# Eight chunks of 2, 2, 4, 4, 4, 16, 16, 16 rows, one fp32 pair, spreads by transposes, an earlier load of the flag

## The diff under test

The similarity is taken in eight chunks instead of ten, the last three of 16 rows (four pieces each). Their second piece is added row by row on GpSimd, the third and the fourth on VectorE. One pair is multiplied in fp32 instead of two. GpSimd no longer waits for low parts and folded sums between its additions. In the graph stage the summed flags are read and loaded into a register between the replacing steps, and the branch is decided before the wait for the keeping steps; the product that sums the flags stands one product earlier on TensorE. In the layers, the two factors of a group are spread by transposes of a broadcast column instead of fp32 products with a matrix of ones or twos, and the diagonal matrix that the latter needed is gone.

```diff
--- before.py
+++ after.py
@@ -24,7 +24,7 @@
 
 
 
-CHUNKS = [2, 2, 4] + [8] * 7
+CHUNKS = [2, 2, 4, 4, 4, 16, 16, 16]
 RING_ROWS = 32
 FIRST_ROW = [sum(CHUNKS[:k]) for k in range(len(CHUNKS) + 1)]
 FIRST_PAIR = [r // 2 for r in FIRST_ROW]
@@ -36,34 +36,32 @@
 FIRST_LOADS = 2
 PIECES = [(k, i) for k, rows in enumerate(CHUNKS) for i in range(max(rows // PIECE, 1))]
 SQ_SLOTS, PAIR_SLOTS = 5, 4
-DIRECT = 2
+DIRECT = 1
 TAIL_PAIRS = 2
 
 
 
 
-SIM_TENSOR = ("warm20 reduce0 reduce1 ml0 expand0 ml1 ml2 expand1 reduce2 ml3 expand2 gram0 gram1 reduce3 gram2 "
-              "expand3 gram3 gram4 reduce4 gram5 gram6 expand4 reduce5 gram7 expand5 gram8 gram9 reduce6 gram10 "
-              "gram11 expand6 gram12 gram13 reduce7 gram14 gram15 expand7 gram16 gram17 reduce8 gram18 gram19 "
-              "expand8 gram20 gram21 reduce9 gram22 gram23 expand9 gram24 gram25 gram26 gram27 gram28 gram29")
-SIM_SCALAR = ("square0 square1 wl0 root0 wl1 widen0 wl2 root1 wl3 widen1 square2 square3.0 root2 widen2 mlhi0 mlhi1 "
-              "mlhi2 mlhi3 square3.1 hi2 hi3 square4.0 square4.1 root3 widen3 square5.0 hi4 square5.1 hi5 square6.0 "
-              "root4 hi6 hi7 widen4 square6.1 hi8 root5 hi9 widen5 square7.0 hi10 hi11 square7.1 hi12 hi13 "
-              "square8.0 root6 hi14 widen6 hi15 square8.1 hi16 hi17 square9.0 root7 hi18 widen7 hi19 square9.1 hi20 "
-              "hi21 root8 hi22 widen8 vh0 vh1 hi23 hi24 hi25 root9 hi26 widen9 hi27 vh2 vh3 hi28 hi29 oh0 oh1 hi30 "
-              "oh2 oh3 hi31 gh0 gh1 gh2 gh3 exps")
-SIM_VECTOR = ("one1 invert0 wlow0 wlow1 invert1 wlow2 wlow3 scale0 two2 scale1 invert2 scale2 scale3 add3.1 two3 "
-              "one3 lo2 lo3 invert3 add4.1 scale4 scale5 lo4 two4 one4 lo5 scale6 scale7 invert4 lo6 two5 one5 lo7 "
-              "scale8 scale9 invert5 scale10 scale11 lo8 lo9 two6 one6 scale12 scale13 lo10 lo11 scale14 scale15 "
-              "invert6 lo12 lo13 two7 one7 scale16 scale17 lo14 lo15 scale18 scale19 invert7 lo16 lo17 two8 one8 "
-              "scale20 scale21 lo18 lo19 scale22 scale23 invert8 lo20 lo21 two9 one9 scale24 scale25 lo22 lo23 "
-              "scale26 scale27 invert9 lo24 lo25 scale28 scale29 lo26 lo27 scale30 scale31 lo28 lo29 lo30 lo31 ol0 "
-              "ol1 ol2 ol3 gates")
+SIM_TENSOR = ("warm20 reduce0 reduce1 ml0 expand0 ml1 ml2 ml3 expand1 reduce2 gram0 expand2 reduce3 gram1 reduce4 "
+              "expand3 gram2 expand4 gram3 gram4 gram5 reduce5 expand5 gram6 gram7 gram8 gram9 gram10 gram11 gram12 "
+              "reduce6 gram13 expand6 gram14 gram15 gram16 gram17 gram18 gram19 reduce7 gram20 expand7 gram21 "
+              "gram22 gram23 gram24 gram25 gram26 gram27 gram28 gram29")
+SIM_SCALAR = ("square0 square1 wl0 wl1 root0 widen0 wl2 wl3 root1 square2 widen1 mlhi0 mlhi1 mlhi2 mlhi3 square3 "
+              "root2 hi1 widen2 square4 root3 hi2 hi3 square5.0 widen3 root4 square5.1 widen4 hi4 square5.2 hi5 "
+              "square5.3 hi6 hi7 square6.0 root5 widen5 hi8 hi9 square6.1 square6.2 hi10 hi11 hi12 square6.3 "
+              "square7.0 hi13 hi14 root6 hi15 widen6 square7.1 hi16 hi17 square7.2 hi18 square7.3 hi19 hi20 root7 "
+              "hi21 widen7 hi22 oh0 oh1 hi23 hi24 oh2 hi25 hi26 vh0 oh3 hi27 hi28 hi29 hi30 vh1 gh0 gh1 vh2 gh2 "
+              "exps hi31 gh3 vh3")
+SIM_VECTOR = ("one1 wlow0 wlow1 invert0 scale0 wlow2 wlow3 invert1 two2 scale1 invert2 two3 lo1 one3 scale2 scale3 "
+              "two4 one4 invert3 lo2 invert4 lo3 scale4 scale5 scale6 scale7 lo4 add5.2 lo5 add5.3 two5 one5 lo6 "
+              "invert5 lo7 scale8 scale9 lo8 lo9 scale10 scale11 scale12 scale13 lo10 scale14 lo11 add6.2 lo12 "
+              "add6.3 two6 one6 lo13 scale15 invert6 lo14 lo15 scale16 scale17 scale18 lo16 scale19 lo17 add7.2 "
+              "lo18 lo19 add7.3 scale20 two7 one7 lo20 scale21 scale22 invert7 lo21 scale23 lo22 scale24 scale25 "
+              "lo23 lo24 scale26 lo25 ol0 ol1 scale27 scale28 lo26 lo27 scale29 ol2 lo28 scale30 lo29 scale31 lo30 "
+              "lo31 gates ol3")
 SUMMED_BY_TENSOR = (0, 2)
-SIM_POOL = ("low4 row5.1.0 row5.1.1 row5.1.2 row5.1.3 row6.1.0 row6.1.1 row6.1.2 row6.1.3 folded6 row7.1.0 "
-            "row7.1.1 low11 row7.1.2 row7.1.3 folded7 row8.1.0 row8.1.1 low15 row8.1.2 row8.1.3 folded8 row9.1.0 "
-            "row9.1.1 low19 row9.1.2 row9.1.3 low21 vl0 vl1 low23 vl2 vl3 low25 mls0 mls1 low27 mls2 mls3 low31 "
-            "gl0 gl1 gl2 gl3")
+SIM_POOL = ("row5.1.0 row5.1.1 row5.1.2 row5.1.3 row6.1.0 row6.1.1 row6.1.2 row6.1.3 row7.1.0 row7.1.1 row7.1.2 "
+            "row7.1.3 vl0 vl1 gl0 gl1 vl2 vl3 mls0 gl2 mls1 mls2 gl3 mls3")
 
 
 
@@ -163,7 +161,7 @@
         small["at"] += (size + 31) // 32 * 32
         assert small["at"] <= x_ring, name
 
-    for name in ("ident", "ones", "twos", "adj", "mask"):
+    for name in ("ident", "ones", "adj", "mask"):
         put(name, [P, P])
     put("ident_b", [P, P], BF16)
     put("self_b", [P, P], BF16)
@@ -191,6 +189,7 @@
             put(f"sq_{m}{g}", [P, GROUP])
             put(f"row_{m}{g}", [P, 4, GROUP])
         put(f"norm{g}", [P, 3, GROUP])
+        put(f"twice{g}", [P, GROUP])
 
 
     at("x_ring", x_ring, [P, RING_ROWS, N])
@@ -246,7 +245,7 @@
         free += 2 * FOUR
     at("zz_next", free, [P, GROUP, 2, P])
     free += FOUR // 2
-    for name in ("on_diag_l0", "on_diag_g0", "on_diag_l1", "on_diag_g1", "d_norm", "k_mat"):
+    for name in ("on_diag_l0", "on_diag_g0", "on_diag_l1", "on_diag_g1", "k_mat"):
         at(name, free, [P, GROUP, P])
         free += ROW
     assert free <= xn
@@ -279,7 +278,7 @@
 
 
 CONSTANTS = 5 + len(set(CHUNKS))
-FILLED = CONSTANTS + 5 + COUNTS
+FILLED = CONSTANTS + 4 + COUNTS
 
 
 def make_constants(nc, pool, c, cleared, filled):
@@ -303,7 +302,6 @@
     pool.wait_ge(filled, CONSTANTS - 2)
     nc.gpsimd.tensor_copy(c["ident_b"][:], c["ident"][:]).then_inc(filled, 1)
     nc.gpsimd.tensor_scalar(c["self_b"][:], c["ident"][:], SELF, None, ALU.mult).then_inc(filled, 1)
-    nc.gpsimd.memset(c["twos"][:], 2.0).then_inc(filled, 1)
     nc.gpsimd.iota(c["rank2"][:], pattern=[[2, 8]], base=SIGNS_AT_TOPK, channel_multiplier=0,
                    allow_small_or_imprecise_dtypes=True).then_inc(filled, 1)
     nc.gpsimd.memset(c["thr"][:, 0, :], FIRST_THRESHOLD).then_inc(filled, 1)
@@ -511,14 +509,8 @@
             nc.gpsimd.tensor_tensor(c["ml_lo"][:, t, cols], c["raw_ml"][:, t, cols], c["ml_hi"][:, t, cols].bitcast(F32),
                                     ALU.subtract).then_inc(ml_split, 1)
 
-        def after_one(k):
-            pool.wait_ge(*vector_done("one", k))
-
-        def after_low(u):
-            pool.wait_ge(lo_ready, u - DIRECT + 1)
-
         make_constants(nc, pool, c, cleared, filled)
-        run(SIM_POOL, {"low": after_low, "folded": after_one, "row": row, "mls": ml_part, "vl": v_part, "gl": g_part})
+        run(SIM_POOL, {"row": row, "mls": ml_part, "vl": v_part, "gl": g_part})
 
     @block.vector
     def _(dve):
@@ -721,13 +713,13 @@
 POOL_PARTS = [("vo", 0), ("vo", 1), ("vo", 2), ("vo", 3), ("xw", 4), ("xw", 5), ("xw", 6), ("xw", 7)]
 OWN_PARTS = [("xw", 0), ("xw", 1), ("xw", 2), ("xw", 3), ("mg", 3), ("mg", 2), ("mg", 1), ("mg", 0)]
 GRAPH_TENSOR = ("product0 product1 product2 product3 product4 product5 product6 product7 product8 product9 product10 "
-                "product11 flags product12 product13 degrees0 degrees1 degrees2 degrees3 product14 product15 "
+                "flags product11 product12 product13 degrees0 degrees1 degrees2 degrees3 product14 product15 "
                 "mix0 mix1 spread mix2 mix3")
 GRAPH_SCALAR = ("rows0 rows1 rows2 rows3 count0.0 count0.1 count1.0 count1.1 full0 count2.0 count2.1 full1 count3.0 "
                 "count3.1 last2 last3 last0 last1 full2 full3 own0 own1 own2 own3 full4 full5 full6 full7 own4 own5 "
                 "root graph0 graph1 graph2 graph3 own6 own7 column")
 GRAPH_VECTOR = ("high0 high1 part0 part1 high2 high3 late0 late1 late2 late3 count0 count1 count2 count3 "
-                "left2 left3 top2 top3 left0 left1 top0 top1 raise replace2 replace3 replace0 replace1 flags "
+                "left2 left3 top2 top3 left0 left1 top0 top1 raise replace2 replace3 flags load replace0 replace1 "
                 "keep2 keep3 keep0 keep1 branch own0 own1 own2 own3 own4 own5 roots graph0 graph1 graph2 graph3 own6 own7")
 
 
@@ -1114,17 +1106,22 @@
             with nc.allow_low_precision(reason="a sum of small whole numbers"):
                 nc.vector.tensor_reduce(c["any_bad"][:], flag_bank[:, 0:44], AX, ALU.add).then_inc(bad_known, 1)
 
+        verdict = []
+
+        def load_verdict():
+            dve.wait_ge(bad_known, 1)
+            verdict.append(dve.value_load(c["any_bad"][0:1, 0:1], min_val=0, max_val=P * 44))
+
         def branch():
-            dve.wait_ge(bad_known, 1)
+            with dve.If(verdict[0] > 0):
+                select_slowly()
+
             dve.wait_ge(kept, NT)
```

(43 more changed lines are left out.)

## The program it belongs to

```python
x = layernorm(x + L0(x, adj, bias));  x = layernorm(x + L1(x, ...))       # x: (64, 128, 512)

# L0: xn = x as (512, 64, 128)
x_norm   = xn / max(norm(xn, axis=-1), 1e-12)
mean_sim = einsum('nbl,mbl->nm', x_norm, x_norm) / 64
A   = the k = 153 largest of each row of mean_sim without the own one, elsewhere 0
deg = A.sum(0);  dinv = where(deg > 0, rsqrt(deg), 0)
out = einsum('sd,sbl->dbl', dinv[:, None] * A * dinv, xn @ adj) + bias

# L1: h is (64, 128, 512)
z_l, z_g, v = h @ W_lang.T, h @ W_grav.T, h @ W_V.T
zn  = z_l / max(norm(z_l), 1e-8);  A_l = max(zn @ zn.T, 0) * not_eye
d2  = max(sq + sq.T - 2 z_g @ z_g.T, 0);  A_g = exp(-d2 / (2 sigma^2)) * not_eye
K   = w_l * row_stochastic(A_l * mask) + (1 - w_l) * row_stochastic(A_g * mask)
out = (K @ v) @ W_O.T
```

## The kernel as it stood

| what | value |
|---|---|
| device time, median of 3 runs | 294.04 us (293.88 to 294.15) |
| the profiled execution | 295.88 us, its slowest core's span 293.9 us |
| spans of the eight cores | 284.6 to 293.9 us |
| PE busy, of the span | 277.3 us (94%) |
| DVE busy, of the span | 218.6 us (74%) |
| ACT, POOL busy | 158.3 us, 83.8 us |
| 36 to 60 us: PE, DVE busy | 22.44, 21.61 of 24 us |
| 60 to 90 us: PE, DVE busy | 26.99, 28.08 of 30 us |
| 90 to 120 us: PE, DVE busy | 30.00, 27.25 of 30 us |
| 171 to 173 us: PE busy | 0.54 of 2 us |
| granted TensorE clock, 175 to 185 us | 0.50 on core 5, 1.00 on core 2 |

### Its profile

One profiled execution on the slowest core, in us unless ns is written; L12 is line 12 of the kernel. 1 busy time (PEld: TensorE's weight loads), 2 busy tenths in 40 slices (PEclk: granted clock), 3 DMA queues, 4 the chain that ended last, 5 costly groups with the idle time before them and its releaser, 6 DMA issues.

```text
span 293.9 us, 4126 instructions; the slowest of 8 cores (284.6 to 293.9 us)
## 1 busy us (share of the span) xinstructions
PE 277.3 (94%) x1502; PEld 237.2 (81%) x1502; DVE 218.6 (74%) x368; ACT 158.3 (54%) x261; POOL 83.8 (28%) x87
## 2 busy tenths in 40 slices
PE   8899998959999999999999979998999999999991
PEld 3799888748898889889888979886888988887870
DVE  0546789899899999798799944139897275687984
ACT  3658576594666363458389714003566133737764
POOL 4000009625181940598205590000000020121310
PEclk9989889998999999988999985799999999999997
DMA  6999993487693004220000000004000000000033
GB/s 148 299 283 284 265 342 118 128 192 220 166 334 94 0 3 141 59 88 0 0 4 0 0 4 0 0 0 112 33 1 0 2 0 0 3 0 0 2 144 143
DMA packets 10246, 26.56 MB, mean 90 GB/s; under 512 B 1392, under 2 KB 1520, under 8 KB 10224
## 3 DMA queue, kind: packets, MB, share of 16 engines
q1 hardware_dynamic: 10224, 26.29, 30.2%
HBM read 24.18 MB, written 2.10 MB: 89 GB/s over the span
## 4 chain that ended last, share of the span: by engine, by line
PE 79%; DVE 10%; issue 5%; DMA 3%; ACT 1%; DVEq 0%; ACTq 0%; SPq 0%
PE bank L662 18%; PE bank L669 9%; PE bank L1282 8%; PE bank L1280 8%; PE bank L1281 8%; PE bank L823 5%; PE bank L617 3%; DMA raw_l<-in_L_gnn_W_lang 3%; PE bank L681 3%; PE bank L813 2%; PE bank L666 2%; PE bank L782 2%; DVE xn L563 2%; PE bank L640 2%; DVE stats L1606 2%
## 5 line engine op out<-in xcount | busy, mean ns | idle before, releaser
L662 PE MATMUL bank<-xn_lo,xn_hi 128*128 128x512 f32 x240 | 92.6, 415 | 3.6 <-DVE xn_lo L569 3.6
L669 PE MATMUL bank<-xn_hi 128*128 128x256 f32 x240 | 69.1, 288 | 0.0
L662 PEld LDWEIGHTS bank<-xn_lo,xn_hi 128*128 128x128 f32 x240 | 47.6, 198 | 12.1 <-DVE xn_lo L569 4.6
L446 ACT ACTIVATE xn_hi<-xn 128x1024 fp32r<-128x1024 f32 x30 | 31.6, 1062 | 38.7 <-PE bank L669 31.7
L493 POOL TENSOR_TENSOR sq<-sq 128x512 f32<-128x512 f32 x20 | 32.1, 1634 | 65.5 <-ACT sq L422 56.6
L669 PEld LDWEIGHTS bank<-xn_hi 128*128 128x128 f32 x240 | 47.7, 199 | 2.6
L563 DVE TENSOR_TENSOR xn<-x_ring,bank 128x1024 f32<-128x1024 f32 x32 | 37.6, 1212 | 10.0 <-PE bank L648 10.0
L569 DVE TENSOR_TENSOR xn_lo<-xn,xn_hi 128x1024 fp32r<-128x1024 f32 x30 | 41.7, 1425 | 0.9 <-ACT xn_hi L446 0.9
L422 ACT ACTIVATE sq<-x_ring 128x2048 f32<-128x2048 f32 (+1 forms) x17 | 30.8, 1810 | 9.5 <-DMA x_ring<-in_x 8.2
L1558 POOL TENSOR_TENSOR on_diag_g<-raw_o,ident 128x512 f32<-128x512 f32 x1 | 1.8, 1793 | 59.4 <-ACT raw_o L1438 59.4
L666 PE MATMUL bank<-xn_hi 128*128 128x256 f32 x60 | 17.2, 287 | 0.0
(11 more groups left out here) (256 smaller groups left out, 661.2 us busy)
## 6 DMA issues: line engine op xcount, KB each, us to landing
x_ring<-in_x SPq DMA_DIRECT2D x32, 512.0 KB, 11.1
x_sb<-in_x_own SPq DMA_DIRECT2D x8, 256.0 KB, 7.0
out<-raw_o SPq DMA_DIRECT2D x8, 256.0 KB, 2.1
raw_l<-in_L_gnn_W_lang SPq DMA_DIRECT2D x4, 256.0 KB, 9.2
raw_v<-in_L_gnn_W_V SPq DMA_DIRECT2D x1, 1024.0 KB, 8.6
raw_o<-in_L_gnn_W_O SPq DMA_DIRECT2D x1, 1024.0 KB, 10.9
raw_g<-in_L_gnn_W_grav SPq DMA_DIRECT2D x1, 1024.0 KB, 5.1
x_next<-in_x_own SPq DMA_DIRECT2D x4, 256.0 KB, 3.6
```

The lines of the kernel that those rows point to most:

```text
L446: nc.scalar.activation(xn_hi[:, s, :, :], xn[:, s, :, :], ACT.Copy).then_inc(hi_ready, 1)
L662: nc.tensor.matmul(banks[t][:], left, xn_lo[:, s, j, :], start=first and (t > 0 or DIRECT == 0), stop=last_row and t > 0, skip_group_check ...
L669: return nc.tensor.matmul(hh(banks, t).rearrange("p (m n) -> p m n", n=P), left, blocks[:, a:b + 1:b - a, :], start=False, stop=last_row, ...
```

## A guess before measuring

TensorE was taken to bound the kernel where the change acts; its terms summed to -7.5 us, less 1.5 us given back as waits from added VectorE work, leaving -6: 288.0 us, range 283.5 to 292.5 us.

## On the chip

The edit saved 2.6% of the run time.

| what | before | after |
|---|---|---|
| device time, median (4 runs each) | 293.96 us (293.09 to 294.15) | 286.03 us (285.23 to 286.69) |
| ratio, 95% interval | | 0.9735 (0.9702 to 0.9767) |
| profiled execution, its slowest core's span | 295.88, 293.9 us | 286.69, 284.7 us |
| spans of the eight cores | 284.6 to 293.9 us | 279.9 to 284.7 us |
| mean granted clock, by core | 0.935 to 0.987 | 0.945 to 0.963 |

A forecast was written before the change was run, and what follows sets the result against it.

The forecast's parts named there:

- The load: Before the first degree product: earlier value load and branch cut about 2 us, TensorE idle for about 1.5, so -1.5 us.
- the clock was left to the range: Behind the gap before the degree products: closing it might keep the clock up where it fell to 0.50; range only.
- The one fp32 pair turned into a split one: Similarity stage, TensorE: a direct fp32 pair at 4.85 us becomes a split one at 3.07 us, -1.8 us.
- Two reduces and two expands fewer: Similarity stage, TensorE: two reduces at 0.79 us and two expands at 0.44 us drop out, -2.5 us.
- 1.5 us of new waits: Similarity stage: VectorE was 90% busy in the first two thirds, so the stage gives back 1.5 us of waits.
- The spreads by transposes: Layers, TensorE: four fp32 spreads of 0.86 us each become four transposes each, 0.44 us like an expand, -1.7 us.
- VectorE's work: Similarity stage: six whole-piece additions for two, +9.1 us, one more low part, less two folding rounds; about +7 us.
- the strongest way to the slower side: 16-row chunks make VectorE bound the whole similarity stage; 7 us more against 3.2 saved, 297.8 us; slower overall given 0.09.

## Looking back

### Why the prediction came out near, and where it was wrong

The forecast was 288.0 us by a sum of -6 us; the kernel took 286.03 us against 293.96 us. The direction and the range held, but no term of the sum measured as it was priced: two that were counted too small made up for two that brought next to nothing. That the sum came within 2 us is in part luck.

The main cause is in two parts, each shown by a run. First, the flag's value is loaded between the replacing steps, so that TensorE does not stand still before the degree products and keeps its clock there: put into the kernel before alone, on one chip, this took the median span of the cores at high clock (a mean granted clock above 0.955) from 287.7 to 283.5 us. Second, the plan of chunks with its orders of operations and without GpSimd's waits: taken back alone, it raised that median from 278.4 to 283.8 us (the runs without a low core took 282.6 us with the new plan, one run, and 286.5 and 288.8 us with the old). 4.2 and 5.4 us, less 0.3 us for the rest of the change (one fp32 pair and the transposes, 283.8 against 283.5 us), are the 9.3 us between 287.7 and 278.4 us. In the two executions first compared the median core went from 290.8 to 282.0 us.

- The load was to give 1.5 us, TensorE's idle share of about 2 us of waiting, and the clock was left to the range. That term was mis-sized: it is 4.2 us. The mechanism was right (behind the keeping steps VectorE's next instruction came 3.87 us later before, 0.52 us after) but the larger part is the clock. The time up to the first degree product fell by 1.0 us. Before, six of eight cores were slow behind it, one with a clock of 0.50 for 13 us after a gap of 1.5 us; the stretch to the first column scaling took 16.0 to 22.5 us and after the change 16.0 to 16.2 us. With the old load alone put back, the clock fell on all eight cores and the stretch took 21.2 us in place of 18.5. The gap makes the fall possible, not certain: two cores of the kernel before had the gap, one of them for 2.0 us, and took 16.0 and 16.1 us.
- The one fp32 pair turned into a split one was to give 1.8 us. This step failed. On a chip where the clock was mostly 0.81 the kernel with two fp32 pairs was no slower than those with one (core median 295.1 us against 296.2 us for one that also had the fp32 spreads), and with the old chunks the two changes together, this and the transposes, measured 0.3 us slower. The pair lies ahead of a wait: TensorE stands for 1.79 us before it can expand the first 16-row chunk, at 52.5 us with two fp32 pairs and at 52.8 us with one. The price was also too high: in the 9.70 us taken for two fp32 pairs lie 0.22 us of other products, and the second pair ran at a lower clock, 5.1 us against 4.4 us for the first. Against 3.07 us for a split pair at full clock that leaves 1.3 us.
- Two reduces and two expands fewer were to give 2.5 us, less 1.5 us of new waits. At like clock the chunk plan with its orders gave 5.4 us. New waits did come, for the additions of the first large chunk, but older ones near 60 us went: from 36 to 90 us TensorE stood for 3.5 us in place of 4.8 (medians of eight cores), so the waits fell by 1.3 us where they were to grow. And the first pair started sooner, which was not foreseen: at 21.5 to 22.5 us in six profiled kernels with the new orders, at 23.1 to 24.8 us in five with the old. In the two executions first compared the first pair started 3.3 us sooner, and the stretch of the pairs took 119.5 us in place of 120.9, less of a gain than the 3.2 us of the later chip, since a pair late in the stage took 3.23 us in place of 3.07: TensorE was granted 0.90 to 0.93 from 90 to 120 us, where before it had had 1.00 on six cores and 0.96 on two.
- The spreads by transposes were to give 1.7 us. This step failed too: they gave 0.2 us at full clock and at most 1 us at 0.81. The products did shrink as forecast, from 0.86 to 0.43 us a spread, but 1.1 us came back as a wait of TensorE for VectorE's combination of the second group, a wait that neither the kernel before has nor the changed one with the fp32 spreads.
- VectorE's work was to grow by about 7 us, and the strongest way to the slower side had it as the bound of the stage. The whole-piece additions cost 9.1 us more, exactly as counted, but VectorE's sum fell by 4.3 us, since its low parts ran 161 ns shorter with fewer GpSimd additions beside them and two half-piece additions and the folding went.

Not settled: what of the new orders starts the first pair earlier; how the 5.4 us divide between the fewer reduces and expands, the orders and GpSimd's dropped waits; and why the clock was 0.90 to 0.93 late in the stage. The dense work alone does not draw that lower clock: on the two later chips the eight profiled high-clock cores of the same kernel had 1.00 from 90 to 120 us. Whether the changed kernel is at the low level of 0.81 more often is open too: on one chip 34 of 40 of its cores were low, against 34 of 56 before and 2 of 32 with the old chunks, on the other 16 of 48 against 20 of 88 and 15 of 64. It matters, since on that last chip the kernel before with the new load alone had the lowest device time, 288.3 us against 294.7 us of the changed kernel, by being seldom low (8 of 56 cores).

### What to carry to other kernels

Before counting a saved product, look for the next place where its engine stands still: what is saved ahead of that wait can be lost in it. Before pricing a gap of TensorE by its idle time, look at the granted clock behind it on every core; here 1.2 us of waiting cost 2.7 us more through the clock. And where the clock differs from core to core, compare cores at like clock, since the device time of the slowest core can turn the verdict round.

### What the runs showed of the hardware

With the old load put back, a gap of 1.35 us of TensorE, in work that was otherwise unbroken, was followed by granted clocks of 0.61 and 0.58 over the next ten us on the core looked at, and by the same 21.2 us stretch on all eight; without the gap the clock stayed at its level, 0.81 or 1.00, on the cores shown. In the kernel before a gap of 1.5 us was followed by 13 us at 0.50 on one core and one of 2.0 us by no fall on another, so the length of the gap alone does not decide.

Beside 0.50 and 1.00 the records show a long-held 0.81. It cost 13.5 us of a 280 us kernel (278.4 to 291.9 us on one chip, same kernel). The Trainium skill, page "TensorE: Matmul & The Clock Gate", part 1, section "Seeing it yourself", tells of such a third state, 13/16 of the clock, that a current limit puts on a whole die when three or more of its cores run dense products. The value agrees, 0.8125 against 0.81. The extent does not: in one execution of the changed kernel cores 0 and 1 of a die had a mean clock of 0.886 and 0.885 while cores 2 and 3 of the same die had 0.977 and 0.978, and there the measurement decides. Cores 0 and 2 of that die in the same 30 us, both busy throughout (granted clock third from the end):

```profile
90.00:120.00 30.00, 30.00 (x163) 27.08 (x162) 28.86 (x27) 13.61 (x17) 1.29 (x1) 0.81 0.24 81
90.00:120.00 30.00, 30.00 (x184) 26.73 (x183) 29.86 (x29) 13.53 (x18) 1.81 (x1) 1.00 0.27 94
```

Loading one value from SBUF into a register stopped VectorE for 0.94 us, from the end of the reduction that made it to the next instruction.
